# A deformable convolution, slice attention and an expert layer on one core: attention norm to GpSimd, picks and additions gathered at other slots

## Chip, cores and metric

The kernel runs on one core of a Trainium2 chip as one program with an instruction stream for each engine: TensorE (PE, weight loads as PEld), VectorE (DVE), ScalarE (ACT), GpSimd (POOL) and SyncE (SP), which issues most DMAs. The metric is device time in microseconds (us) of one execution; lower is better.

## What is computed

Four images of 32x32 positions and 128 channels pass through three residual blocks.

```python
x = x + conv(_gn(x))                  # deformable: 8 groups, 9 taps, bilinear sampling
t = _to_tokens(x)                     # 1024 tokens of 128 channels an image
t = t + attn(_ln_t(t))                # 8 heads, 32 slices, a temperature per token and head
t = t + ffn(_ln_t(t))                 # top 2 of 8 experts: 128 -> 512 -> gelu -> 128
```

Of the attention three pieces matter here. `_ln_t` is (t - mean) / sqrt(var + eps) over the channels. The temperature is 0.5 + clip(x_proj @ W_temp.T + b_temp, -0.4, 0.4), and the logits are divided by it. The result is added to t with an output bias b_out. Of the expert layer: each token's two expert rows are computed in an order sorted by expert, picked back into token order, and added to the token with their gate weights.

## The kernel before

The convolution is cut into 32 image-groups of 10 slots each, 80 slots an image; the 80 slots of image b's convolution are called stretch b. Every engine walks the same slots in program order and meets the others at semaphores. In a slot TensorE makes the `products` of a column matrix `xsb` and a row matrix `ysb` into PSUM (L1027); VectorE (`take`, L1786) or, at certain slots, ScalarE (the lift, L1437) copies them out as `asb`, which frees the PSUM bank. The products of slot n need the takes up to slot n-3. After the products of the first slot of a group of ten, TensorE makes the `contract` of the group before (L1043, 256 small matmuls), which needs all its copies; ScalarE copies that out (L1428), and one group later `project` (L1051) multiplies by the output weights. The matrices come from VectorE's x distances (L1751), ScalarE's edges and ramps (L1413, L1419), VectorE's y ramp (L1777), and GpSimd's y distances (L889) and `weigh` (L900, two 128x576 multiplies). The weigh made at slot n feeds the products of slot n+4. At slots 44 to 57 VectorE makes the y distances (L1760) in GpSimd's place.

Into these slots the rest is woven by tables. `PE_STEPS`, `ACT_STEPS` and `DVE_STEPS` (L74 to L84) give for each engine the slot of each step of the attention, the router and the sort of image b-1 in stretch b. Behind slot 79 the same count runs on for image b-2: slots 80 and up are slot 0 and up of the next stretch. Those carry the experts' tiles (slots 64 to 87), the picks and the additions:

```python
PICK_SLOT, PICK_SLOTS = 89, 24
ADD_SLOT, ADD_SLOTS = 143, 15
```

The 16 picks of an image (L864, GpSimd's indirect DMAs of 128 rows, issued by GpSimd and so in its queue) thus stand at slots 9 to 32 of stretch b+2, and the 16 additions (VectorE, L2087, 128x128, each waits for its pick) at slots 63 to 77 of that stretch. Stretch 2 has those of image 0, stretch 3 those of image 1. Image 2, called late, and image 3 have theirs in the tail behind slot 319, the picks of image 2 by numbers of their own (`LATE_PICK_SLOT`), image 3 with tables of its own (`ACT_LAST`, `DVE_LAST`).

The steps of the attention around the change, before: ScalarE makes the standard deviation (step "std", L1444) at slot 7; VectorE makes its reciprocal (L1843) and the norm of the eight token tiles (step "normalise", L1845, eight tensor_scalar 128x128) at slot 7 and adds the output bias (step "bout", L1850, 128x1024) at slot 8; TensorE turns the tiles (step "turn_tn", L1141, eight transposes) at slot 9, ScalarE copies them (step "tnT", L1447) at slot 9. At slot 11 TensorE makes the temperatures (step "temps", L1147), VectorE bounds them (L1854, L1856) and takes their reciprocals in halves at slots 12 and 14 (L1858, L1860). TensorE's first logits (L1163, slot 16) wait for the second half. GpSimd's second norm, `normalise_rows` at slot 38, has a multiply of 128x1024 (L838). The sort writes rows out with 16 indirect DMAs (L829) at slots 44 to 55, while VectorE makes the tiles' columns (steps "columns0" to "columns2", L2010 to L2019, L2022, L2027) at slots 44, 46 and 47.

`side` hands GpSimd its woven steps, `attend` holds those of the engines.

## Time and profile before

| | us |
|---|---|
| median of 3 runs | 1269.87 |
| lowest and highest of them | 1262.55, 1270.61 |
| profiled execution | 1256.5 |
| its span, first to last instruction | 1254.8 |

Some 1.7 us of the profiled execution lie around its span, and it ran 13.4 us below the median of the three. In it PE is busy for 77% of the span, DVE 66%, ACT 63% and POOL 53%. Positions in the span are in us from its start: the contract at slot 10 starts at 335.36 in stretch 1, 602.74 in stretch 2 and 874.64 in stretch 3, the last contract of stretch 3 at 1077.15, and the tail lies behind that. A row of the timeline is a run of equal instructions of one engine: start, duration, engine, line, operation, tiles, count, and in brackets how long the engine was idle before and what released it.

### The profile page before, as it was taken

Reading aid. Unit: us, or ns where it says so; the run is one execution under the profiler, and the core shown is the slowest. Engines: PE = TensorE matmul, PEld = TensorE weight load, DVE = VectorE, ACT = ScalarE, POOL = GpSimd, SP = SyncE. Lnnn points to the kernel's source line nnn. Section 1 sums busy time; section 2 is a strip of 40 time slices with the busy share of each in tenths; the row PEclk is TensorE's granted clock in tenths of the full one; section 3 lists DMA queues with packets and bytes.
Section 4 is the critical chain, followed back from the end, with each engine's and each line's share of the span. In section 5 each row is a group of like instructions: output and inputs, shape, how many; then the busy total and the mean of one; then the engine's idle time right before and its main releaser. Section 6 shows DMA issues by size and latency. Waiting matters only on the chain.

```text
span 1254.8 us, 50908 instructions
## 1 busy us (share of the span) xinstructions
PE 970.8 (77%) x22310; PEld 792.0 (63%) x22310; DVE 828.5 (66%) x1556; ACT 785.5 (63%) x1474; POOL 661.5 (53%) x627
## 2 busy tenths in 40 slices
PE   4477785877679776899788768997897767687974
PEld 3465664666547665787467656887476656467974
DVE  4876857676766876556766875667767758546444
ACT  2676774667566755786677675666767557345652
POOL 2665543465545567443666585444666675102374
PEclk9699797988889888999899788999998779898997
DMA  7803130132000133373111313553111330543713
GB/s 160 173 25 59 49 74 24 59 57 85 25 7 26 36 105 100 92 209 111 47 40 36 93 52 89 160 162 104 39 38 32 106 93 20 153 135 113 208 50 97
DMA packets 142782, 104.80 MB, mean 84 GB/s; under 512 B 43698, under 2 KB 125939, under 8 KB 142051
## 3 DMA queue, kind: packets, MB, share of 16 engines
q1 hardware_dynamic: 138242, 92.68, 26.9%
q0 software_dynamic: 4320, 8.86, 2.3%
q8 instruction: 178, 2.92, 1.0%
q14 instruction: 42, 0.34, 0.1%
HBM read 76.32 MB, written 25.19 MB: 81 GB/s over the span
## 4 chain that ended last, share of the span: by engine, by line
PE 53%; ACT 19%; DVE 16%; issue 6%; POOL 3%; DMA 2%; SPq 0%; DVEq 0%; POOLq 0%; ACTq 0%
PE ps L1043 14%; PE ps L1027 9%; ACT xsb L1419 7%; PE ps L1270 7%; PE ps L1283 6%; PE ps L1051 5%; DVE asb L1786 4%; ACT asb L1437 2%; ACT xsb L1413 2%; DVE ysb L1777 2%; ACT osp L1428 2%; PE ps L983 2%; PE ps L1163 2%; PE ps L1165 1%; PE ps L1202 1%
## 5 line engine op out<-in xcount | busy, mean ns | idle before, releaser
L900 POOL TENSOR_TENSOR ysb<-ysb,rw 128x576 f32<-128x576 f32 x300 | 338.9, 1151 | 333.4 <-DVE ysb L1777 332.9
L1027 PE MATMUL ps<-xsb,ysb 64*64 64x96 f32 x11008 | 324.6, 268 | 105.8 <-DVE asb L1786 35.7
L1027 PEld LDWEIGHTS ps<-xsb,ysb 64*64 64x64 f32 x11008 | 275.3, 148 | 165.7 <-issue 80.2
L1419 ACT ACTIVATE xsb<-xsb,pick 128x576 f32<-128x576 f32 (+1 forms) x480 | 337.7, 752 | 5.2
L1786 DVE COPY asb<-ps 128x960 f32<-128x960 f32 (+1 forms) x208 | 216.6, 1045 | 110.9 <-PE ps L1043 102.9
L1043 PE MATMUL ps<-asb,vd 32*32 32x258 f32 x8192 | 182.3, 388 | 17.5 <-issue 9.1
L1428 ACT ACTIVATE osp<-ps 128x258 f32<-128x258 f32 x128 | 43.0, 444 | 238.3 <-PE ps L1043 238.3
L889 POOL TENSOR_TENSOR ysb<-rw,count 128x576 f32<-128x576 f32 (+1 forms) x122 | 140.6, 1153 | 72.3 <-PE ps L1027 71.9
L1043 PEld LDWEIGHTS ps<-asb,vd 32*32 32x32 f32 x8192 | 123.0, 103 | 66.4 <-issue 34.2
L1511 ACT ACTIVATE region<-ps,b_col 128x128 f32<-128x128 f32 x368 | 105.3, 371 | 70.8 <-PE ps L1270 70.5
L1751 DVE TENSOR_TENSOR xsb<-rw,ps 128x576 f32<-128x576 f32 (+1 forms) x150 | 108.3, 722 | 47.1 <-PE ps L1027 45.2
L1777 DVE SCALAR_TENSOR_TENSOR ysb<-ysb,ps 128x576 f32<-128x576 f32 (+1 forms) x158 | 113.8, 720 | 0.0
L1413 ACT ACTIVATE xsb<-xsb 128x576 f32<-128x576 f32 (+1 forms) x160 | 105.7, 661 | 4.7 <-DVE xsb L1751 4.6
L1437 ACT ACTIVATE asb<-ps 128x768 f32<-128x768 f32 x112 | 93.9, 838 | 11.6 <-PE ps L1027 11.4
L1051 PE MATMUL ps<-outw,osp 128*128 128x128 f32 x512 | 77.3, 313 | 8.5 <-issue 5.7
L1051 PEld LDWEIGHTS ps<-outw,osp 128*128 128x128 f32 x512 | 70.9, 222 | 13.7 <-issue 9.5
L1270 PE MATMUL ps<-region,ring 128*128 128x128 f32 x488 | 71.2, 290 | 8.7 <-DVE region L2037 3.5
L1795 DVE TENSOR_TENSOR x_tok<-x_tok,ps 128x1024 f32<-128x1024 f32 x31 | 37.7, 1217 | 60.4 <-PE ps L1051 60.4
L1270 PEld LDWEIGHTS ps<-region,ring 128*128 128x128 f32 x488 | 60.7, 195 | 18.5 <-issue 10.4
L1283 PE MATMUL ps<-ring,region 128*128 128x128 f32 x488 | 66.9, 282 | 1.6 <-DVE region L2055 1.3
L1283 PEld LDWEIGHTS ps<-ring,region 128*128 128x128 f32 x488 | 61.6, 198 | 2.4 <-issue 1.6
L864 POOL DMA_INDIRECT picked<-expert_rows,row_no x48 | 48.7, 1015 | 26.0 <-DMA expert_rows<-region 15.3
(311 smaller groups left out, 1215.7 us busy)
## 6 DMA issues: line engine op xcount, KB each, us to landing
ring<-in_L_ffn_W SPq DMA_DIRECT2D x122, 256.0 KB, 3.3
vd<-group_values SPq DMA_DIRECT2D x128, 128.0 KB, 2.6
set_rows<-ring SPq DMA_DIRECT2D x4, 1376.0 KB, 6.3
rw<-set_rows SPq DMA_DIRECT2D x30, 172.0 KB, 3.8
group_values<-region SPq DMA_DIRECT2D x32, 128.0 KB, 3.5
asb<-in_L_ffn_W SPq DMA_DIRECT2D x16, 256.0 KB, 5.5
region<-sorted_rows SPq DMA_DIRECT2D x6, 512.0 KB, 5.2
expert_rows<-region SPq DMA_DIRECT2D x6, 512.0 KB
```

Source lines behind the costliest of these rows:

```text
L889: pl.tensor_tensor(ysb[:, ch % DEPTH, 0:sets, NU - 1, :], rows_of(ig)[:, 1, first:first + sets].rearrange("p (s o) -> p s o", o=1) .broadc ...
L900: pl.tensor_tensor(ysb[:, ch % DEPTH, 0:sets, u, :], ysb[:, ch % DEPTH, 0:sets, NU - 1, :], rows_of(ig)[:, 2 + u, first:first + sets].rear ...
L1027: last = pe.matmul(ps[64 * j:64 * j + 64, bank + i, NV * GRID * q:NV * GRID * (q + 1)], ysb[rows, ch % DEPTH, col, :, :].rearrange("p u y ...
L1043: last = pe.matmul(ps[32 * jc:32 * jc + 32, j, 0:NI * AM], vd[rows, ig % 2, x, :], asb[rows, x, :, :].rearrange("p i n -> p (i n)"), start ...
L1051: last = pe.matmul(pcol(project_bank(ig), t), osp[:, ig % 2, t // 4, t // 2 % 2, t % 2 * P:(t % 2 + 1) * P], outw[:, ig % G, :], start=Tru ...
L1270: last = pe.matmul(ps[:, hidden_bank(b, i), j * P:(j + 1) * P], ring_part(b, i, 0)[:, j * P:(j + 1) * P], turned_rows(b, i), start=True, s ...
L1283: last = pe.matmul(ps[:, expert_bank(b, i), 0:C], hT[:, i % 2, j, :], ring_part(b, i, 1)[:, j * P:(j + 1) * P], start=(j == 0), stop=(j == ...
L1413: act.activation(away, away, ACT.Relu, bias=1.0, scale=-1.0).then_inc(s.x_within, 1)
L1419: act.activation(xsb[:, ch % DEPTH, 0:sets, v, :], xsb[:, ch % DEPTH, 0:sets, NV - 1, :], ACT.Relu, bias=pick[:, v:v + 1], scale=-1.0).the ...
L1437: act.activation(asb[:, :, :, first:first + m].rearrange("p x i m -> p i x m"), ps[:, bank:bank + 2, 0:GRID * m].rearrange("p i (m x) -> p ...
L1777: dve.scalar_tensor_tensor(v, v, 0.0, units.rearrange("p (o q) -> p o q", o=1) .broadcast_to([P, sets, GRID]), ALU.max, ALU.min).then_inc( ...
L1786: dve.tensor_copy(asb[:, :, :, first:first + m].rearrange("p x i m -> p i x m"), ps[:, bank:bank + 2, 0:GRID * m].rearrange("p i (m x) -> ...
```

## The change

Five things move; what is computed stays.

1. For images 0 to 2 GpSimd makes the norm: a new function `centre_rows`, called behind the weigh of slot 6, subtracts the mean (128x1024), multiplies by the reciprocal (128x1024) and adds the output bias (128x1024). VectorE keeps the reciprocal of slot 7 alone. Image 3 stays on VectorE.
2. The steps around it shift: ScalarE's "std" from slot 7 to 6 and its "tnT" from 9 to 10; TensorE's "turn_tn" from 9 to 10 and "temps" from 11 to 12; VectorE's "temps" from 11 to 12 and its first reciprocal from 12 to 13, its second stays at 14.
3. The columns of the tiles go from slots 44, 46, 47 to 49, 51, 53 (images 0 to 2).
4. The picks of images 0 and 1 go from 24 slots at 9 to 32 to 15 slots at 57 to 71 of the same stretch.
5. Their additions go from 15 slots at 63 to 77 to 7 slots at 72 to 78; late image 2's in the tail are packed into 7 slots likewise. The store of a finished image follows one slot later.

The diff, with the table of steps cut to two of its lines and the semaphore's name in the list of events left out:

```diff
-DVE_STEPS = {3: ("stats",), 7: ("normalise",), 8: ("bout",), 11: ("temps",), 12: ("recip0",), 14: ("recip1",),
+DVE_STEPS = {3: ("stats",), 7: ("normalise",), 12: ("temps",), 13: ("recip0",), 14: ("recip1",),
...
-NORMAL_SLOT = 38
+CENTRE_SLOT, NORMAL_SLOT = 7, 38
...
-PICK_SLOT, PICK_SLOTS = 89, 24
-ADD_SLOT, ADD_SLOTS = 143, 15
+PICK_SLOT, PICK_SLOTS = 137, 15
+ADD_SLOT, ADD_SLOTS = 152, 7
...
+            def centre_rows(b):
+
+                pl.wait_ge(s.values_stored, 16 * G * B)
+                pl.wait_ge(s.rows_stored, 16 * B)
+                pl.wait_ge(s.ln_recip, b + 1)
+                if b:
+                    pl.wait_ge(s.xn_ready, b)
+                x1 = image(b)
+                pl.tensor_tensor(tn_tok, x1, f_mv[:, :, 0:1].broadcast_to([P, NT, C]), ALU.subtract).then_inc(s.centred, 1)
+                pl.wait_ge(s.centred, b + 1)
+                pl.tensor_tensor(tn_tok, tn_tok, f_r[:, :].rearrange("p (t o) -> p t o", o=1).broadcast_to([P, NT, C]),
+                                 ALU.mult).then_inc(s.tile_normalised, 1)
+                pl.tensor_tensor(x1, x1, boutb_b[:, :].rearrange("p (o c) -> p o c", o=1).broadcast_to([P, NT, C]),
+                                 ALU.add).then_inc(s.bout_added, 1)
...
                 for b_, at in (works(b, slot) if b < B else tail_works(slot)):
+                    if at == CENTRE_SLOT and b_ < B - 1:
+                        centre_rows(b_)
...
-                    chain(s.ln_recip, dve.reciprocal(f_r[:, :], f_sd[:, :]), b + 1)
+                    dve.reciprocal(f_r[:, :], f_sd[:, :]).then_inc(s.ln_recip, 1)
+                    if b < B - 1:
+                        return
+                    dve.wait_ge(s.ln_recip, b + 1)
```

What this does to the order of the instructions is shown at four places. In the changed file the lines stand lower: weigh is L918, GpSimd's y distances L907, the picks L880, the take L1804, the x distances L1769, the y ramp L1795, the additions L2108.

GpSimd at slots 4 to 9 of stretch 2, before: weighs and y distances, then the first picks.

```order
L900 TENSOR_TENSOR ysb<-ysb,rw 128x18x32 x2
L889 TENSOR_TENSOR ysb<-rw,count 128x18x32
L900 TENSOR_TENSOR ysb<-ysb,rw 128x18x32 x2
L889 TENSOR_TENSOR ysb<-rw,count 128x16x32
L900 TENSOR_TENSOR ysb<-ysb,rw 128x18x32 x2
L864 DMA picked<-expert_rows,row_no 128x128 x2
L889 TENSOR_TENSOR ysb<-rw,count 128x16x32
```

The same place in the changed kernel, with the three operations of `centre_rows`.

```order
L918 TENSOR_TENSOR ysb<-ysb,rw 128x18x32 x2
L843 TENSOR_TENSOR region<-x_tok,f_mv 128x1024
L845 TENSOR_TENSOR region<-region,f_r 128x1024
L847 TENSOR_TENSOR x_tok<-x_tok,boutb_b 128x1024
L907 TENSOR_TENSOR ysb<-rw,count 128x18x32
L918 TENSOR_TENSOR ysb<-ysb,rw 128x18x32 x2
L907 TENSOR_TENSOR ysb<-rw,count 128x16x32
L918 TENSOR_TENSOR ysb<-ysb,rw 128x18x32 x2
```

The three operations stand behind a weigh and ahead of the y distances that followed it; no pick follows.

VectorE at slots 11 to 14 of stretch 2, before: the take of products, the two bounds of the temperatures, the first reciprocal, one slot's x distances, y ramp and take, the second reciprocal.

```order
L1786 COPY asb<-ps 128x2x32x15
L1854 TENSOR_SCALAR region<-ps,btemp_col 128x512
L1856 TENSOR_SCALAR region<-region 128x512
L1858 RECIPROCAL region<-region 128x256
L1751 TENSOR_TENSOR xsb<-rw,ps 128x16x32
L1777 SCALAR_TENSOR_TENSOR ysb<-ysb,ps 128x16x32
L1786 COPY asb<-ps 128x2x32x15
L1860 RECIPROCAL region<-region 128x256
```

The same place in the changed kernel.

```order
L1804 COPY asb<-ps 128x2x32x15
L1875 TENSOR_SCALAR region<-ps,btemp_col 128x512
L1877 TENSOR_SCALAR region<-region 128x512
L1769 TENSOR_TENSOR xsb<-rw,ps 128x16x32
L1795 SCALAR_TENSOR_TENSOR ysb<-ysb,ps 128x16x32
L1804 COPY asb<-ps 128x2x32x15
L1879 RECIPROCAL region<-region 128x256
L1881 RECIPROCAL region<-region 128x256
```

Both reciprocals now follow the take of the later slot; the two bounds stand where they stood on VectorE, while on TensorE the matmuls that they wait for are one slot later, behind the products of another slot.

GpSimd at slots 60 to 66 of stretch 3, before: weighs and y distances by turns.

```order
L900 TENSOR_TENSOR ysb<-ysb,rw 128x18x32 x2
L889 TENSOR_TENSOR ysb<-rw,count 128x16x32
L900 TENSOR_TENSOR ysb<-ysb,rw 128x16x32 x2
L889 TENSOR_TENSOR ysb<-rw,count 128x18x32
L900 TENSOR_TENSOR ysb<-ysb,rw 128x16x32 x2
L889 TENSOR_TENSOR ysb<-rw,count 128x18x32
L900 TENSOR_TENSOR ysb<-ysb,rw 128x18x32 x2
```

The same place in the changed kernel, with the picks.

```order
L918 TENSOR_TENSOR ysb<-ysb,rw 128x18x32 x2
L880 DMA picked<-expert_rows,row_no 128x128 x2
L907 TENSOR_TENSOR ysb<-rw,count 128x16x32
L918 TENSOR_TENSOR ysb<-ysb,rw 128x16x32 x2
L880 DMA picked<-expert_rows,row_no 128x128 x2
L907 TENSOR_TENSOR ysb<-rw,count 128x18x32
L918 TENSOR_TENSOR ysb<-ysb,rw 128x16x32 x2
L880 DMA picked<-expert_rows,row_no 128x128 x2
L907 TENSOR_TENSOR ysb<-rw,count 128x18x32
```

Two picks now stand between each weigh and the next y distances.

VectorE at slots 74 to 79 of stretch 3, before: takes, additions and y ramp.

```order
L1786 COPY asb<-ps 128x2x32x12
L2087 SCALAR_TENSOR_TENSOR x_tok<-picked,g_w,x_tok 128x128
L1777 SCALAR_TENSOR_TENSOR ysb<-ysb,ps 128x16x32
L1786 COPY asb<-ps 128x2x32x15
L2087 SCALAR_TENSOR_TENSOR x_tok<-picked,g_w,x_tok 128x128
L1786 COPY asb<-ps 128x2x32x12
L2087 SCALAR_TENSOR_TENSOR x_tok<-picked,g_w,x_tok 128x128
L1786 COPY asb<-ps 128x2x32x12
L2087 SCALAR_TENSOR_TENSOR x_tok<-picked,g_w,x_tok 128x128 x2
L1786 COPY asb<-ps 128x2x32x12 x3
```

The same place in the changed kernel.

```order
L2108 SCALAR_TENSOR_TENSOR x_tok<-picked,g_w,x_tok 128x128 x2
L1795 SCALAR_TENSOR_TENSOR ysb<-ysb,ps 128x16x32
L1804 COPY asb<-ps 128x2x32x15
L2108 SCALAR_TENSOR_TENSOR x_tok<-picked,g_w,x_tok 128x128 x3
L1804 COPY asb<-ps 128x2x32x12
L2108 SCALAR_TENSOR_TENSOR x_tok<-picked,g_w,x_tok 128x128 x2
L1804 COPY asb<-ps 128x2x32x12
L2108 SCALAR_TENSOR_TENSOR x_tok<-picked,g_w,x_tok 128x128 x2
L1804 COPY asb<-ps 128x2x32x12
L2108 SCALAR_TENSOR_TENSOR x_tok<-picked,g_w,x_tok 128x128 x3
L1804 COPY asb<-ps 128x2x32x12 x2
```

The additions of slots 63 to 71 are gone from ahead of this, and two or three stand where one stood.

## Rows read from the trace of the kernel before

**Rows 1.** The page: chain by engine; the products of TensorE with their waits.
```profile
PE 53%; ACT 19%; DVE 16%; issue 6%; POOL 3%; DMA 2%; SPq 0%; DVEq 0%; POOLq 0%; ACTq 0%
...
L1027 PE MATMUL ps<-xsb,ysb 64*64 64x96 f32 x11008 | 324.6, 268 | 105.8 <-DVE asb L1786 35.7
```

**Rows 2.** Timeline, norm of image 1: start us, us, engine, line, [idle before <- releaser].
```profile
593.31 2.27 POOL L900 TENSOR_TENSOR ysb<-ysb,rw 128x576 f32<-128x576 f32 x2 [2.50 <-DVE ysb L1777]
...
594.65 3.67 DVE L1845 TENSOR_SCALAR region<-x_tok,f_mv,f_r 128x128 f32<-128x128 f32 x8
...
598.37 1.09 PE L1141 MATMUL ps<-ident,region 128*128 128x128 f32 x8 [4.06 <-DVE region L1845]
...
602.74 4.64 PE L1043 MATMUL ps<-asb,vd 32*32 32x258 f32 x212 [0.27 <-ACT asb L1437]
```

**Rows 3.** Groups by line: TensorE's turns of the normed tiles, four images.
```profile
L1141 PE MATMUL ps<-ident,region 128*128 128x128 f32 x32 | 7.0, 391 | 18.1 <-DVE region L1845 18.1
```

**Rows 4.** Timeline: GpSimd's 128x1024 multiply, VectorE beside it; the norm of image 3.
```profile
966.96 1.92 POOL L838 TENSOR_TENSOR region<-region,norms 128x1024 f32<-128x1024 f32 x1
...
965.95 3.01 DVE L1963 TENSOR_TENSOR chosen<-count,top_f 128x64 f32<-128x64 f32 x2
...
1091.12 2.13 DVE L1845 TENSOR_SCALAR region<-x_tok,f_mv,f_r 128x128 f32<-128x128 f32 x8
```

**Rows 5.** Timeline, image 1's temperatures, and a contract without them (437.80).
```profile
437.80 1.72 PE L1027 MATMUL ps<-xsb,ysb 64*64 64x96 f32 x72 [1.03 <-ACT osp L1428]
...
609.02 1.06 PE L1147 MATMUL ps<-region,wtc 128*32 128x512 f32 x8
...
609.19 1.16 DVE L1786 COPY asb<-ps 128x960 f32<-128x960 f32 x1 [5.33 <-PE ps L1043]
...
612.38 1.75 DVE L1858 RECIPROCAL region<-region 128x256 f32<-128x256 f32 x1
...
616.26 1.74 DVE L1860 RECIPROCAL region<-region 128x256 f32<-128x256 f32 x1
...
618.06 2.07 PE L1163 MATMUL ps<-region,wc 128*128 128x512 f32 x2 [0.24 <-DVE region L1860]
```

**Rows 6.** Timeline, POOL at the sort of image 0.
```profile
456.53 2.26 POOL L900 TENSOR_TENSOR ysb<-ysb,rw 128x576 f32<-128x576 f32 x2 [1.12 <-DVE ysb L1777]
```

**Rows 7.** Timeline, POOL: two picks of image 0; slots 57 to 72 of stretch 2, first and shortest gap.
```profile
607.38 1.01 POOL L864 DMA_INDIRECT picked<-expert_rows,row_no  x1
...
608.70 0.95 POOL L864 DMA_INDIRECT picked<-expert_rows,row_no  x1 [0.30 <-issue]
...
615.36 2.05 POOL L900 TENSOR_TENSOR ysb<-ysb,rw 128x512 f32<-128x512 f32 x2 [3.29 <-DVE ysb L1777]
...
762.72 2.27 POOL L900 TENSOR_TENSOR ysb<-ysb,rw 128x576 f32<-128x576 f32 x2 [3.95 <-DVE ysb L1777]
...
790.89 2.32 POOL L900 TENSOR_TENSOR ysb<-ysb,rw 128x576 f32<-128x576 f32 x2 [2.17 <-DVE ysb L1777]
```

**Rows 8.** Groups by line: all additions. Timeline, stretch 2: one on VectorE beside GpSimd.
```profile
L2087 DVE SCALAR_TENSOR_TENSOR x_tok<-picked,g_w,x_tok 128x128 f32<-128x128 f32 x64 | 25.5, 427 | 16.7 <-DMA picked<-expert_rows,row_no 9.3 <-DMA picked<-token_rows 7.4
...
787.58 1.29 DVE L2087 SCALAR_TENSOR_TENSOR x_tok<-picked,g_w,x_tok 128x128 f32<-128x128 f32 x1
```

**Rows 9.** Timeline, end of stretch 3: POOL and PE.
```profile
1040.99 2.15 POOL L900 TENSOR_TENSOR ysb<-ysb,rw 128x512 f32<-128x512 f32 x2 [3.16 <-DVE ysb L1777]
...
1049.77 2.32 POOL L900 TENSOR_TENSOR ysb<-ysb,rw 128x576 f32<-128x576 f32 x2 [0.40 <-DVE ysb L1777]
...
1053.64 2.32 POOL L900 TENSOR_TENSOR ysb<-ysb,rw 128x576 f32<-128x576 f32 x2 [0.39 <-DVE ysb L1777]
...
1069.67 2.15 POOL L900 TENSOR_TENSOR ysb<-ysb,rw 128x512 f32<-128x512 f32 x2 [0.90 <-DVE ysb L1777]
...
1072.04 0.89 PE L1027 MATMUL ps<-xsb,ysb 64*64 64x96 f32 x32 [0.44 <-POOL ysb L900]
...
1077.15 4.00 PE L1043 MATMUL ps<-asb,vd 32*32 32x258 f32 x188
```

More of the change, by code:

```diff
@@ L72 @@
 TURN_SLOT, JOIN_SLOT = 10, 12
-PE_STEPS = {9: ("turn_tn",), 11: ("temps",), 16: ("logits0",), 17: ("logits1",), 18: ("logits2",), 19: ("logits3",),
+PE_STEPS = {10: ("turn_tn",), 12: ("temps",), 16: ("logits0",), 17: ("logits1",), 18: ("logits2",), 19: ("logits3",),
             21: ("turn_e0",), 23: ("turn_e1",), 25: ("sums",), 26: ("eid",), 27: ("M",), 28: ("out",),
@@ L77 @@
             43: ("ranks",), 44: ("turn_gate",), 45: ("b2",)}
-ACT_STEPS = {7: ("std",), 9: ("tnT",), 16: ("logits0",), 17: ("logits1",), 18: ("logits2",), 19: ("logits3", "exp0"),
+ACT_STEPS = {6: ("std",), 10: ("tnT",), 16: ("logits0",), 17: ("logits1",), 18: ("logits2",), 19: ("logits3", "exp0"),
              21: ("e0", "exp1"), 23: ("e1",), 25: ("sums",), 27: ("M",),
              31: ("std1",), 33: ("std2",), 35: ("xt",), 38: ("exp",), 42: ("xn",), 44: ("gateT",)}
-DVE_STEPS = {3: ("stats",), 7: ("normalise",), 8: ("bout",), 11: ("temps",), 12: ("recip0",), 14: ("recip1",),
+DVE_STEPS = {3: ("stats",), 7: ("normalise",), 12: ("temps",), 13: ("recip0",), 14: ("recip1",),
              16: ("logits0",), 17: ("logits1", "max0"), 18: ("logits2",), 19: ("logits3", "max1"),
@@ L84 @@
              32: ("normalise1",), 36: ("second", "top"), 40: ("gates",), 43: ("rows",),
-             44: ("columns0",), 45: ("b2",), 46: ("columns1",), 47: ("columns2",)}
-ACT_LAST = {**ACT_STEPS, 5: ("std",), 7: (), 15: ("warm",), 20: ("exp1",), 19: ("logits3", "exp0"), 21: ("e0",)}
-DVE_LAST = {**DVE_STEPS, 6: ("normalise",), 7: (), 12: ("recip0", "recip1"), 14: (), 34: ("second", "normalise2"), 36: ("top",)}
-NORMAL_SLOT = 38
+             45: ("b2",), 49: ("columns0",), 51: ("columns1",), 53: ("columns2",)}
+ACT_LAST = {**ACT_STEPS, 5: ("std",), 6: (), 15: ("warm",), 20: ("exp1",), 19: ("logits3", "exp0"), 21: ("e0",)}
+DVE_LAST = {**DVE_STEPS, 44: ("columns0",), 46: ("columns1",), 47: ("columns2",), 49: (), 51: (), 53: (),
+            6: ("normalise",), 7: (), 8: ("bout",), 12: ("temps", "recip0", "recip1"), 13: (), 14: (), 34: ("second", "normalise2"), 36: ("top",)}
+CENTRE_SLOT, NORMAL_SLOT = 7, 38
 WEIGHT_SLOT = 45
@@ L118 @@
 projected half_projected half_added conv_added
-ln_chain ln_stats ln_std ln_recip tile_normalised tn_turned tnT_copied
+ln_chain ln_stats ln_std ln_recip centred tile_normalised tn_turned tnT_copied
 temps_summed scale_chain rtemp_ready bout_added logits_summed logits_biased logits_done
```

## The prediction

> **What bounds the kernel now.** I read the page first, for the engines, then the chain of waits, then the timeline at each place that the change touches. On the chain TensorE holds 53%, ScalarE 19%, VectorE 16% and GpSimd 3% [rows 1]: TensorE sets the pace, but it stops at places, and its products waited 35.7 us for VectorE's takes [rows 1]. No engine is the bound everywhere, so what each edit is worth is read at its own place: which wait ends last there. The places are the norm (slots 7 to 10), the temperatures (11 to 16), the sort (44 to 56) and the end of a stretch (57 to 79).
>
> **The norm.** Before the change VectorE's eight norms of image 1 run from 594.65 for 3.67 us, TensorE waits 4.06 us and turns at 598.37, and the contract starts at 602.74 [rows 2]. Over the four images that wait is 18.1 us [rows 3]. Alone, without work on GpSimd, the same eight took 2.13 us [rows 4]. After the change GpSimd's subtract and multiply make the norm. The nearest row is its multiply of the same 128x1024 at slot 38, 1.92 us [rows 4]. They can't start before the weigh of slot 6 is done, at 593.31 + 2.27 = 595.6 [rows 2], so the tiles are normed at 595.6 + 2 x 1.92 + 0.1 = 599.5, 1.2 us later than before (598.3). But TensorE now turns one slot later, and VectorE's next take is not held behind 3.67 us of norm, so the products of slot 9 are made during the wait. Behind the turn stand one slot's products instead of two: 599.6 + 1.1 (turn) + 1.1 (products) = 601.8 for the contract against 602.74. I take 0.9 us gained an image, 2.7 us for three. The bias add, another 1.92, holds GpSimd until 601.4; the y distances behind it (1.16) then end at 602.6, and the next weigh, before at 601.73, is 0.9 us late. It feeds products behind the contract, which cover it. The ends: all of the 4.06 gained, -12.2 us for three; GpSimd's operations at 3.0 us each, as long as VectorE's two small ones beside its multiply took (L1963) [rows 4], +1.2 an image, +3.6.
>
> The trace has 1.92 us for this multiply on GpSimd [rows 4]. The Trainium skill (GPSIMD Engine Reference, section 3.1) gives 4497 ns on GpSimd for an addition of 2048 elements a partition, 2293 ns on VectorE, and the rule to leave elementwise work to VectorE. By it, scaled to 1024 elements, an estimate of 2.25 us, the norm would be ready 0.7 us later and this term -0.2 an image; the row is shorter, and I go by it.
>
> **The temperatures.** Let T be the end of a contract, 609.1. Before, TensorE makes the temperatures at once (609.02), VectorE takes, bounds, makes both reciprocals with one slot's distances, ramp and take between them, and the second ends at 616.26 + 1.74 = 618.0, T + 8.9; the logits start on it at 618.06 [rows 5]. VectorE has no idle time in this, so it sets the length. After, the matmuls of the temperatures stand behind another slot's products. These start at T + 1.0, as behind a contract without temperatures [rows 5], and take 0.9, a slot's 32 of them in a row [rows 9]. With 1.06 for the temperatures VectorE can begin to bound at T + 3.1; its take ends at T + 1.2, and no other work stands between. Then 2.1 us for the bounds (612.38 less the take's end at 610.3), 2.1 for distances, ramp and take (616.26 less 614.13), and 3.5 for the two reciprocals [rows 5]: T + 10.8. The logits come 1.9 us later, and their chain behind them has TensorE, ScalarE and VectorE waiting for each other in turn, so it is not caught up. Three images: +5.8 us. The ends: +1.0 each if the products start at T, +2.5 each if the next take is also late: +3 to +7.5. Below nothing is excluded, as the same VectorE work stands ahead of the second reciprocal and starts later.
>
> **The columns.** At slot 46 GpSimd waited 1.12 us for VectorE's y ramp [rows 6], which stood behind the columns; from there GpSimd runs weighs and sort DMAs without a gap to the end of the sort. That wait goes, GpSimd starts about 1.0 earlier and TensorE with it; where the columns land, VectorE waits for GpSimd anyway. Three images: -3.0 us (ends -3.5 and 0).
>
> **The picks.** Where they were they cost nothing: after two of them GpSimd still idled 3.29 us, waiting for VectorE [rows 7], so their removal gains nothing there. Where they go they cost 0.95 + 0.30 = 1.25 us each of GpSimd's queue [rows 7]. In stretch 2, slots 57 to 72, GpSimd has seven gaps, the first 3.95 us and the shortest 2.17 [rows 7], and two picks (2.5) fit all but that one. The additions there stand beside a TensorE that experts' tiles keep busy; one took 1.29 us on VectorE beside GpSimd where the mean is 0.43 [rows 8], and slots 72 to 78 hold 16 where they held seven. I take +0.5 us (ends 0 and +4).
>
> In stretch 3 there are no tiles, and GpSimd is tight: two weighs start 3.87 us apart with 0.39 idle [rows 9]. Two picks between them don't fit. From the weigh at 1040.99 (slot 62) on GpSimd has seven weighs at 2.2 (15.5), five y distances at 1.16 (5.8) and eleven picks at 1.25 (13.8) to the end of the weigh of slot 74: 1040.99 + 35.1 = 1076.1, against 1069.67 + 2.15 = 1071.8 before [rows 9]. The products of slot 78 followed that weigh at 1072.04, and the last contract at 1077.15 [rows 9]; both move by 4.3 us. On VectorE nine additions leave the slots before 72, which helps nothing if GpSimd is the bound, and the denser ones behind cost 0.2. So +4.5 us (ends +2, if GpSimd's earlier gaps take more, and +9, if additions and weighs slow each other).
>
> **The tail.** Late image 2's 16 additions are packed into 7 slots, up to one more a slot at 0.43 [rows 8], some 1 us late for the tiles; its store goes out earlier by about as much. GpSimd's queue of picks and scatters there keeps its order. I take 0 (ends -2 and +2).
>
> **The sum.** -2.7 + 5.8 - 3.0 + 0.5 + 4.5 + 0 = +5.1 us, against the profiled execution's 1256.5: 1261.6. That execution lies 13.4 us below the median of the three runs, 1269.87, on whose scale the forecast is 1275.0.
>
> **The rivals.** *Relief of VectorE wins.* The norm waits of 18.1 us in all [rows 3] lose the three of about 4.1, and the columns their 3.0, while TensorE has work enough at slot 12 to hide the later temperatures: -12.2 - 3.0 = -15.2, so 1254.7. For it speaks that 3.67 us of VectorE work per image go where TensorE waited for just that; against it, that GpSimd cannot be done before 599.5, and that the logits waited for VectorE's last reciprocal.
>
> *The end of stretches 2 and 3 is the bound (slower).* The place is slots 57 to 79. Its price is the picks as above plus additions at 1.29 [rows 8] instead of 0.43 us: 16 x 0.86 = 14 us in stretch 3, of which GpSimd's lateness covers about half, 7, and 4 in stretch 2; with 5.1 that is +16, so 1286. It decides from the point where additions beside weighs or picks take about 0.8 each. For it speaks [rows 8]; against it, that 16 additions now stand mostly behind the last picks. The trace shows VectorE's L1963 at 3.01 us for two small operations while GpSimd multiplied [rows 4]. The Trainium skill (GPSIMD Engine Reference, section 1) says that GpSimd shares its SBUF interface with VectorE and that instructions with two SBUF inputs contend; the additions have two, and by that rule they would be long beside every weigh. The rows agree in part.
>
> *The terms cancel.* GpSimd makes up its picks in the gaps of the contract and the takes set the end of stretch 3 as before (+1 instead of +4.5), and the temperatures cost +1.0 an image: -2.7 + 3 - 3 + 1.5 = -1, so 1269.
>
> **Chances.** The forecast 0.45, cancelling terms 0.17, VectorE's relief 0.19, the slower rival 0.19. A measurement tells about 1%, 12.7 us: faster needs less than 1257.2, which most of the relief case reaches (0.15) and a little of the others (0.02); slower needs more than 1282.6, which the slower rival reaches mostly (0.15) and the forecast's upper end (0.04). That leaves 0.64 for no change. The forecast's own range, from the ends of its terms, is 1266 to 1284; the range to hold 8 in 10 reaches into the rivals, 1257 to 1288.
>
> **What would show it.** Right: the turns of image 1 start about 1 us later than at 598.37 and the contract about 1 us earlier; 10.8 us instead of 8.9 from the contract's end to the first logits; no idle time of GpSimd ahead of the weigh at slot 46; in stretch 3 GpSimd without gaps from slot 64 to 74 and the last contract some 4 us later than its neighbours alone would put it. Wrong: turns that follow no wait, additions of over 0.8 us in stretch 3, or gaps left on GpSimd there.

## The result and the profile after

The changed kernel takes 1284.77 us in the median of four runs against 1267.14 us of the kernel before beside it: ratio 1.0133, 95% interval 1.0089 to 1.0178. A later group of six runs gave 1281.99 against 1265.65, ratio 1.0118 (1.0069 to 1.0167). It is slower by 15 to 18 us; the forecast was slower by 5. Ratios leave out the executions that took over 1.5% longer than the fastest of their kernel; medians hold all.

The profiled execution of the changed kernel took 1285.46 us, close to its median, while that of the kernel before (1256.5) lay 11 below its own. So the two traces differ by 29 us where the medians differ by 18, and a stage that differs between them needs a third trace. The page first: the chain by engine, and the products with their waits.

```profile
PE 51%; ACT 18%; DVE 15%; issue 7%; POOL 6%; DMA 3%; SPq 1%; DVEq 0%; POOLq 0%; ACTq 0%
...
L1045 PE MATMUL ps<-xsb,ysb 64*64 64x96 f32 x11008 | 335.2, 273 | 113.0 <-DVE asb L1804 43.2
```

Against [rows 1] GpSimd's share of the chain doubles from 3 to 6%, and the products wait 43.2 us for VectorE's takes instead of 35.7.

The norm of image 1 (start, duration, engine, line, idle before and its releaser):

```profile
598.03 2.27 POOL L918 TENSOR_TENSOR ysb<-ysb,rw 128x576 f32<-128x576 f32 x2 [2.50 <-DVE ysb L1795]
...
600.26 1.90 POOL L843 TENSOR_TENSOR region<-x_tok,f_mv 128x1024 f32<-128x1024 f32 x1
...
602.24 1.90 POOL L845 TENSOR_TENSOR region<-region,f_r 128x1024 f32<-128x1024 f32 x1
...
604.10 2.35 POOL L847 TENSOR_TENSOR x_tok<-x_tok,boutb_b 128x1024 f32<-128x1024 f32 x1
...
604.20 1.97 PE L1159 MATMUL ps<-ident,region 128*128 128x128 f32 x8 [3.30 <-POOL region L845]
...
606.09 1.88 PE L1045 MATMUL ps<-xsb,ysb 64*64 64x96 f32 x40
...
607.90 5.53 PE L1061 MATMUL ps<-asb,vd 32*32 32x258 f32 x212
```

GpSimd's subtract and multiply take 1.90 us each behind the weigh, and TensorE turns on the second one after 3.30 us of idle time, where it waited 4.06 for VectorE [rows 2]. Behind the turn stand 40 products instead of 72. But the turn takes 1.97 us instead of 1.09. From the weigh's start to the contract's it is 607.90 - 598.03 = 9.87 us, against 602.74 - 593.31 = 9.43 before: nothing gained at this image. The 1.09 was the exception, though. In the same trace of the kernel before the turn of image 2 took 1.97 us, as did that of image 0:

```profile
869.40 1.97 PE L1141 MATMUL ps<-ident,region 128*128 128x128 f32 x8 [4.05 <-DVE region L1845]
```

There the weigh starts at 864.34 and the contract at 874.64, so it is 10.30 us against 9.87 after (10.06 against 9.86 at image 0): with both turns slow, the norm on GpSimd gains 0.2 to 0.4 us.

The temperatures of image 1, from TensorE's matmuls to the second logits:

```profile
616.86 1.06 PE L1165 MATMUL ps<-region,wtc 128*32 128x512 f32 x8
...
618.00 0.75 DVE L1875 TENSOR_SCALAR region<-ps,btemp_col 128x512 f32<-128x512 f32 x1 [1.61 <-PE ps L1165]
...
618.78 0.43 DVE L1877 TENSOR_SCALAR region<-region 128x512 f32<-128x512 f32 x1
...
623.17 1.69 DVE L1881 RECIPROCAL region<-region 128x256 f32<-128x256 f32 x1
...
624.92 2.07 PE L1181 MATMUL ps<-region,wc 128*128 128x512 f32 x2 [2.38 <-DVE region L1881]
...
630.50 2.07 PE L1181 MATMUL ps<-region,wc 128*128 128x512 f32 x2
```

The contract ended at 615.1, so the logits start 9.8 us behind it instead of 8.9 [rows 5]. The second bound takes 0.43 us here. Before, it took 1.31, beside GpSimd's y distances, which had started just ahead of it:

```profile
611.02 1.05 POOL L889 TENSOR_TENSOR ysb<-rw,count 128x512 f32<-128x512 f32 x1 [1.36 <-PE ps L1027]
...
611.04 1.31 DVE L1856 TENSOR_SCALAR region<-region 128x512 f32<-128x512 f32 x1
```

Behind the logits' start each row of two matmuls takes 2.07 us where one at the upper level of the clock takes 1.12 (rows of `columns_only` below). The windows show why: TensorE's busy time (first after the length), then PEld, VectorE, ScalarE, GpSimd, then the granted clock as a share of the upper level, the DMA share and GB/s, in pieces of 4 us, the kernel before first.

```profile
613.00:617.00 4.00, 1.29 (x55) 1.10 (x49) 4.00 (x5) 3.94 (x7) 1.65 (x2) 0.95 0.02 4
617.00:621.00 4.00, 3.75 (x25) 1.31 (x19) 3.27 (x4) 1.92 (x3) 3.83 (x5) 0.62 0.08 20
621.00:625.00 4.00, 3.32 (x45) 1.51 (x48) 2.89 (x4) 2.14 (x4) 3.81 (x4) 1.00 0.20 60
```

The same place in the changed kernel.

```profile
622.00:626.00 4.00, 1.62 (x30) 0.86 (x22) 4.00 (x5) 2.91 (x5) 1.78 (x2) 0.74 0.00 0
626.00:630.00 4.00, 4.00 (x32) 1.57 (x34) 1.38 (x3) 0.96 (x2) 3.16 (x3) 0.50 0.16 45
630.00:634.00 4.00, 3.99 (x17) 1.19 (x12) 2.73 (x4) 1.07 (x2) 1.95 (x2) 0.50 0.01 3
634.00:638.00 4.00, 3.99 (x36) 1.92 (x36) 2.06 (x3) 2.75 (x4) 1.48 (x2) 0.55 0.00 0
638.00:642.00 4.00, 3.32 (x37) 1.43 (x38) 2.27 (x4) 2.03 (x3) 0.18 (x1) 1.00 0.00 0
```

Before, TensorE is busy for 1.29 us of four, the clock falls to 0.62 in the next piece and is back at 1.00 behind it. After, it is busy for 1.62 of four, and then the clock stays at 0.50, the 1.2 GHz level, for over 8 us.

The end of stretch 3, GpSimd, VectorE and TensorE:

```profile
1082.95 1.05 POOL L907 TENSOR_TENSOR ysb<-rw,count 128x512 f32<-128x512 f32 x1
...
1083.95 2.27 POOL L918 TENSOR_TENSOR ysb<-ysb,rw 128x576 f32<-128x576 f32 x2
...
1086.37 0.98 POOL L880 DMA_INDIRECT picked<-expert_rows,row_no  x1 [0.16 <-issue]
...
1088.91 0.94 POOL L880 DMA_INDIRECT picked<-expert_rows,row_no  x1 [0.30 <-issue]
...
1093.33 2.15 POOL L918 TENSOR_TENSOR ysb<-ysb,rw 128x512 f32<-128x512 f32 x2 [2.40 <-DVE ysb L1795]
...
1097.69 2.15 POOL L918 TENSOR_TENSOR ysb<-ysb,rw 128x512 f32<-128x512 f32 x2 [2.21 <-DVE ysb L1795]
...
1091.44 0.61 DVE L2108 SCALAR_TENSOR_TENSOR x_tok<-picked,g_w,x_tok 128x128 f32<-128x128 f32 x2 [3.64 <-DMA picked<-expert_rows,row_no]
...
1094.23 1.40 DVE L2108 SCALAR_TENSOR_TENSOR x_tok<-picked,g_w,x_tok 128x128 f32<-128x128 f32 x2
...
1096.42 0.60 DVE L2108 SCALAR_TENSOR_TENSOR x_tok<-picked,g_w,x_tok 128x128 f32<-128x128 f32 x2
...
1094.37 1.56 PE L1045 MATMUL ps<-xsb,ysb 64*64 64x96 f32 x32 [3.90 <-DVE asb L1804]
...
1105.44 3.54 PE L1069 MATMUL ps<-outw,osp 128*128 128x128 f32 x16
...
1108.92 4.01 PE L1061 MATMUL ps<-asb,vd 32*32 32x258 f32 x188
```

From the weigh of slot 62, at 1061.31, to the last pick GpSimd goes from weigh to picks to weigh without a gap. Then it idles 2.40 and 2.21 us ahead of its last two weighs, which wait for VectorE's y ramps. The first additions on VectorE wait 3.64 us for a transfer: the last pick, issued at 1088.91. Behind it TensorE waits 3.90 us for a take, and its products then take 1.56 us for 32 instead of 0.89 [rows 9]; the granted clock from 1094 to 1104 is 0.50, where it was 1.00 at the same place before (1067 to 1077). The last contract starts at 1108.92, against 1077.15.

The starts of the contracts in the timelines cut each trace into stages. In us, the kernel before and the changed one (two executions):

| stage | before | after | after again |
|---|---|---|---|
| slot 10 to 20, stretch 1 (temperatures and logits of image 0) | 36.1 | 38.6 | 40.5 |
| the same, stretch 2 | 35.0 | 40.2 | 38.6 |
| the same, stretch 3 | 33.6 | 43.1 | 36.2 |
| slot 60 to 70, stretch 3 | 26.7 | 31.1 | 32.1 |
| slot 70 to the last contract | 21.2 | 29.7 | 28.5 |
| last contract to the end | 177.6 | 174.8 | 174.5 |

### The profile page after: what moved, and what is told of

It reads as the page before. It is cut to its first block, busy times and chain, and to the rows that moved or that the text cites. A ratio compares the mean times of both kernels' runs of the same rounds, so it can differ in the third digit from the quotient of the medians.

```text
span 1283.7 us, 50895 instructions
## 1 busy us (share of the span) xinstructions
PE 995.4 (78%) x22310; PEld 804.1 (63%) x22310; DVE 809.3 (63%) x1529; ACT 785.5 (61%) x1474; POOL 678.4 (53%) x636
## 3 DMA queue, kind: packets, MB, share of 16 engines
q1 hardware_dynamic: 138242, 92.68, 26.6%
## 4 chain that ended last, share of the span: by engine, by line
PE 51%; ACT 18%; DVE 15%; issue 7%; POOL 6%; DMA 3%; SPq 1%; DVEq 0%; POOLq 0%; ACTq 0%
PE ps L1061 14%; PE ps L1045 11%; ACT xsb L1437 6%; PE ps L1288 5%; PE ps L1069 5%; PE ps L1301 4%; DVE asb L1804 3%; ACT asb L1455 2%; PE ps L1181 2%; POOL picked L880 2%; ACT xsb L1431 2%; DVE ysb L1795 2%; ACT osp L1446 2%; PE ps L1183 2%; DMA ring<-in_L_ffn_W 2%
## 5 line engine op out<-in xcount | busy, mean ns | idle before, releaser
L918 POOL TENSOR_TENSOR ysb<-ysb,rw 128x576 f32<-128x576 f32 x300 | 338.3, 1149 | 334.9 <-DVE ysb L1795 334.4
L1045 PE MATMUL ps<-xsb,ysb 64*64 64x96 f32 x11008 | 335.2, 273 | 113.0 <-DVE asb L1804 43.2
L1045 PEld LDWEIGHTS ps<-xsb,ysb 64*64 64x64 f32 x11008 | 283.6, 152 | 180.3 <-issue 86.1
L1804 DVE COPY asb<-ps 128x960 f32<-128x960 f32 (+1 forms) x208 | 216.0, 1042 | 112.8 <-PE ps L1061 104.1
L1061 PE MATMUL ps<-asb,vd 32*32 32x258 f32 x8192 | 185.9, 395 | 15.9 <-issue 10.0
L907 POOL TENSOR_TENSOR ysb<-rw,count 128x576 f32<-128x576 f32 (+1 forms) x122 | 140.6, 1152 | 78.4 <-PE ps L1045 78.2
L1769 DVE TENSOR_TENSOR xsb<-rw,ps 128x576 f32<-128x576 f32 (+1 forms) x150 | 108.3, 722 | 69.3 <-PE ps L1045 68.1
L1795 DVE SCALAR_TENSOR_TENSOR ysb<-ysb,ps 128x576 f32<-128x576 f32 (+1 forms) x158 | 113.6, 719 | 1.2 <-POOL ysb L907 1.2
L1813 DVE TENSOR_TENSOR x_tok<-x_tok,ps 128x1024 f32<-128x1024 f32 x31 | 37.7, 1217 | 60.7 <-PE ps L1069 60.6
L880 POOL DMA_INDIRECT picked<-expert_rows,row_no x48 | 47.7, 993 | 27.0 <-DMA expert_rows<-region 15.1
```

Of the source, the lines that this page charges most:

```text
L907: pl.tensor_tensor(ysb[:, ch % DEPTH, 0:sets, NU - 1, :], rows_of(ig)[:, 1, first:first + sets].rearrange("p (s o) -> p s o", o=1) .broadc ...
L918: pl.tensor_tensor(ysb[:, ch % DEPTH, 0:sets, u, :], ysb[:, ch % DEPTH, 0:sets, NU - 1, :], rows_of(ig)[:, 2 + u, first:first + sets].rear ...
L1045: last = pe.matmul(ps[64 * j:64 * j + 64, bank + i, NV * GRID * q:NV * GRID * (q + 1)], ysb[rows, ch % DEPTH, col, :, :].rearrange("p u y ...
L1061: last = pe.matmul(ps[32 * jc:32 * jc + 32, j, 0:NI * AM], vd[rows, ig % 2, x, :], asb[rows, x, :, :].rearrange("p i n -> p (i n)"), start ...
L1795: dve.scalar_tensor_tensor(v, v, 0.0, units.rearrange("p (o q) -> p o q", o=1) .broadcast_to([P, sets, GRID]), ALU.max, ALU.min).then_inc( ...
L1804: dve.tensor_copy(asb[:, :, :, first:first + m].rearrange("p x i m -> p i x m"), ps[:, bank:bank + 2, 0:GRID * m].rearrange("p i (m x) -> ...
```

## Experiments

Each kernel was timed in twelve runs beside the kernel before on the same chip (`after_again`: six). The kernels were not all timed together, so they are compared by their ratios to the kernel before.

**Which part costs.** Four kernels undo or make parts of the change.

`columns_only`, the kernel before with the tile columns moved:

```diff
-             44: ("columns0",), 45: ("b2",), 46: ("columns1",), 47: ("columns2",)}
+             45: ("b2",), 49: ("columns0",), 51: ("columns1",), 53: ("columns2",)}
```

> The kernel before with the tile columns at slots 49, 51 and 53 alone. By the first theory (the change's loss comes from late temperatures and from the picks at the end of a stretch, the columns bring about 1 us a stretch): 2 to 4 us faster than before, ratio 0.997 to 0.999, and no idle time of GpSimd ahead of the weigh at slot 46. If the columns do nothing (another wait takes the place): ratio 0.999 to 1.002.

Measured: 1266.11 us, ratio 0.9966 (0.9937 to 0.9995). The weigh at slot 46 of stretch 1 waits 0.21 us instead of 1.12 [rows 6]:

```profile
456.43 2.26 POOL L900 TENSOR_TENSOR ysb<-ysb,rw 128x576 f32<-128x576 f32 x2 [0.21 <-DVE ysb L1777]
```

`picks_adds_only`, the kernel before with picks and additions moved:

```diff
-PICK_SLOT, PICK_SLOTS = 89, 24
-ADD_SLOT, ADD_SLOTS = 143, 15
+PICK_SLOT, PICK_SLOTS = 137, 15
+ADD_SLOT, ADD_SLOTS = 152, 7
```

> The kernel before with the picks at slots 57 to 71 and the additions at 72 to 78 alone. First theory: the first addition waits for the landing of the last pick, VectorE and then TensorE stop with it at the end of stretch 3, TensorE comes back at its lower clock: 8 to 13 us slower, ratio 1.006 to 1.010, all of it in the last two groups of stretch 3. Rival (the loss is the norm and the temperatures, the picks cost only the 4 us of GpSimd's queue): 3 to 5 us slower. Rival (picks and additions carry it all): 16 to 18 us slower.

Measured: 1280.69 us, ratio 1.0083 (1.0046 to 1.0120), by its middle in the window of the first theory; the interval reaches neither rival. Of this trace the stage from slot 60 to 70 of stretch 3 takes 32.6 us, that behind it 28.2.

`picks_adds_back`, the changed kernel with the opposite edit:

> The changed kernel with picks and additions back at slots 9 to 32 and 63 to 77; norm on GpSimd, later steps and later columns stay. First theory: 4 to 10 us slower than before, lost between the contract at slot 10 and the next one, where TensorE runs at its lower clock. Rival (picks and additions carry it all): 1 to 5 us faster, from the columns.

Measured: 1272.72 us, ratio 0.9999 (0.9959 to 1.0039), between the two forecasts: neither was met. Its three stages of the temperatures take 38.6, 38.8 and 38.4 us. Against `columns_only` the norm and the later steps cost 0.3%, some 4 us, which the two intervals don't tell from nothing. So picks and additions carry most of the loss, the norm with its steps by the middles some 4 us, and the columns give 4 back. The parts sum to 1.0082; the changed kernel was at 1.0118 and 1.0133, so 5 to 6 us may be an effect of the parts on each other. The intervals don't settle that.

`temps_back`, the same with the temperatures at slot 11 again (the norm stays on GpSimd):

```diff
-PE_STEPS = {10: ("turn_tn",), 12: ("temps",), ...
+PE_STEPS = {10: ("turn_tn",), 11: ("temps",), ...
...
-DVE_STEPS = {3: ("stats",), 7: ("normalise",), 12: ("temps",), 13: ("recip0",), 14: ("recip1",),
+DVE_STEPS = {3: ("stats",), 7: ("normalise",), 11: ("temps",), 12: ("recip0",), 14: ("recip1",),
```

> As picks_adds_back, and the temperatures again at slot 11 with the first reciprocal at 12; the norm stays on GpSimd and the turn at slot 10. First theory (the late temperatures cost TensorE its clock): 2 to 6 us faster than before. Rival (GpSimd's norm is what costs, through the wait ahead of the turn): as slow as picks_adds_back.

Measured: 1268.89 us, ratio 0.9980 (0.9951 to 1.0008), stages of 34.9, 39.0 and 34.3 us. The middle falls in what the first theory gave, but the interval reaches `picks_adds_back`; two of the three stages speak more clearly.

**Late temperatures or low clock.** The stage falls to the low clock at times without any late step. In the trace of `columns_only`, whose temperatures stand as before, it stays there in stretch 3 (first two rows), while in stretch 2 it is back after the first two matmuls (last two rows):

```profile
892.71 2.08 PE L1163 MATMUL ps<-region,wc 128*128 128x512 f32 x2
...
898.28 2.08 PE L1163 MATMUL ps<-region,wc 128*128 128x512 f32 x2
...
622.46 2.05 PE L1163 MATMUL ps<-region,wc 128*128 128x512 f32 x2 [0.18 <-DVE region L1860]
...
624.45 1.12 PE L1165 MATMUL ps<-region,head_pick 32*128 32x512 f32 x2
```

The stages take 40.4 and 34.8 us. Over eight kernels with the temperatures at slot 11 and nothing repeated (24 such stages) the mean is 36.0 us, and six stages are over 38.3. With the temperatures at slot 12 (twelve stages: both executions of the changed kernel, `picks_adds_back`, `late_temps_ahead`) it is 39.2, with eleven of twelve over 38.3. Of the sixteen matmuls of a stage's logits 4.3 run at the low level in the mean with the temperatures at slot 11, and 8.6 with them at slot 12. In the profiled execution of the kernel before the three stages sum to 104.7 us where three means make 108: some 3 of its 11 us below the median.

`late_temps_busy` is `picks_adds_back` with TensorE's idle time ahead of the logits filled by four repeats of a matmul:

```diff
                     if i == 0:
+                        if woven:
+                            for again in range(4):
+                                pe.matmul(ps[:, bank_of(b, 6), :], wc[:, 0:P], tnT[:, 0:512], start=True, stop=True)
                         pe.wait_ge(s.rtemp_ready, b + 1)
```

> As picks_adds_back, with the first matmul of the first logits made four more times ahead of the wait for the reciprocals (TensorE's idle 2.4 us filled, the result unchanged). First theory (the late temperatures cost through TensorE's lower clock): the stage from the contract at slot 10 to the next falls from 38.5 us to 35 to 36.5 at images 0 to 2, 6 to 9 us less in all than picks_adds_back: ratio to before 0.993 to 0.996. Rival (the longer chain itself costs): the stage stays at 38 us or grows, ratio 0.999 to 1.003.

Measured: 1270.74 us, ratio 1.0010 (0.9982 to 1.0038). The logits run at the upper level, and the stages fall to 36.2, 36.2 and 35.7 us as forecast:

```profile
625.49 3.70 PE L1174 MATMUL ps<-region,wc 128*128 128x512 f32 x8
...
629.02 1.02 PE L1184 MATMUL ps<-region,wc 128*128 128x512 f32 x2
...
629.97 1.12 PE L1186 MATMUL ps<-region,head_pick 32*128 32x512 f32 x2
```

But the whole is no faster. The repeats (first row) take 3.70 us where 2.4 were idle; the stages' lengths include that. In the stage from slot 70 to 80 of stretch 1 the same trace has one wait of 3.7 us for expert weights, where `picks_adds_back` waited 1.1:

```profile
PE ps L1291 <- DMA ring<-in_L_ffn_W: 3.7, 1, 3.7
```

That stage took 43.3 us against 37.7, which takes back 5.6 of the 7.7 us that the three stages of the temperatures are shorter. Why the weights are waited for there is open.

`columns_busy`, the same repeats on `columns_only`:

> As columns_only, with the same four matmuls. First theory: the stage, 35 us in most and 40 in some executions, stays at 34 to 35: 1 to 4 us faster than columns_only, ratio to before 0.993 to 0.996, the fastest of the kernels so far. Rival: no change, 0.996 to 0.999.

Measured: 1274.76 us, ratio 1.0036 (1.0007 to 1.0065), slower than `columns_only`: there TensorE idled only 0.18 us ahead of the logits (row of 622.46), so the repeats are a delay, and its stages take 39.0, 37.9 and 36.5 us. This trace too waits for expert weights from slot 70 to 80 of stretch 1, 3.2 us, and that stage takes 41.6 us against 38.4 in `columns_only`.

`late_temps_ahead` moves the one real matmul that needs no reciprocals ahead of the wait in `picks_adds_back`, and repeats nothing:

```diff
                     if i == 0:
+                        if woven:
+                            pe.matmul(ps[:, bank_of(b, 6), :], wc[:, 0:P], tnT[:, 0:512], start=True, stop=True)
                         pe.wait_ge(s.rtemp_ready, b + 1)
...
-                    pe.matmul(ps[:, bank, :], wc[:, h * P:(h + 1) * P], tnT[:, c * 512:(c + 1) * 512],
-                              start=True, stop=True)
+                    if i or not woven:
+                        pe.matmul(ps[:, bank, :], wc[:, h * P:(h + 1) * P], tnT[:, c * 512:(c + 1) * 512],
+                                  start=True, stop=True)
```

> As picks_adds_back (late temperatures, norm on GpSimd), with the first matmul of the first logits made ahead of the wait for the reciprocals, nothing repeated: the open question of late_temps_busy, whose stage fell to 36 us without the whole getting faster. If TensorE's idle time ahead of the logits is what costs: the stage falls from 38.6 to 36 to 37 us and the whole is 3 to 6 us faster than picks_adds_back, ratio to before 0.995 to 0.998. If shortening it by one matmul is too little for the clock, or the loss comes back elsewhere: stage 38 to 39 or a ratio of 0.999 to 1.002.

Measured: 1266.42 us, ratio 0.9997 (0.9971 to 1.0023), stages of 38.9, 39.8 and 39.1 us.

```profile
621.55 1.12 PE L1173 MATMUL ps<-region,wc 128*128 128x512 f32 x2
...
624.00 1.12 PE L1186 MATMUL ps<-region,head_pick 32*128 32x512 f32 x2 [1.32 <-DVE region L1884]
...
626.87 2.08 PE L1184 MATMUL ps<-region,wc 128*128 128x512 f32 x2 [0.83 <-DVE region L1890]
```

1.32 us of idle time are left ahead of the second row, and the clock falls all the same (last row). What follows from these: with the temperatures late, TensorE mostly starts the logits at the upper level (eleven of twelve stages) and falls to the low one some matmuls later. The slow matmuls take 4.3 us more a stage than at the upper level, with the temperatures at slot 11 it is 2.1; that makes 2.1 of the 3.2 us by which the stage is longer, and the start of the logits, 0.8 to 0.9 us later in most stages, makes most of the rest. Filling the whole wait keeps the clock; that this makes the kernel faster is not shown.

**Why picks and additions cost.** `adds_packed` is the kernel before with the additions alone moved:

```diff
-ADD_SLOT, ADD_SLOTS = 143, 15
+ADD_SLOT, ADD_SLOTS = 152, 7
```

> The kernel before with the additions at slots 72 to 78 alone, the picks where they were. First theory (the first addition's wait for the last pick is what costs): 0 to 2 us slower, no stop of VectorE ahead of the first addition in stretch 3. Rival (sixteen additions in seven slots, beside weighs, cost it): 5 to 10 us slower.

Measured: 1269.64 us, ratio 1.0003 (0.9971 to 1.0035), in the window of the first theory. VectorE adds without a stop, but in this trace the last stage of stretch 3 takes 26.6 us instead of 21.2:

```profile
1077.90 0.63 DVE L2087 SCALAR_TENSOR_TENSOR x_tok<-picked,g_w,x_tok 128x128 f32<-128x128 f32 x2
...
1085.08 1.65 DVE L2087 SCALAR_TENSOR_TENSOR x_tok<-picked,g_w,x_tok 128x128 f32<-128x128 f32 x3
...
1083.23 1.56 PE L1027 MATMUL ps<-xsb,ysb 64*64 64x96 f32 x32 [1.49 <-DVE asb L1786]
...
1090.43 1.56 PE L1027 MATMUL ps<-xsb,ysb 64*64 64x96 f32 x32 [1.02 <-DVE asb L1786]
...
1091.92 3.78 PE L1051 MATMUL ps<-outw,osp 128*128 128x128 f32 x16
```

From 1077.0 to 1092.0 VectorE has no idle time, and the last five products each wait for one of its takes. It makes sixteen additions in the stage, in 6.3 us, where eight took 2.7; three of them took 1.65 us beside a weigh (row of 1085.08) and 0.87 without. So the last product starts 21.4 us behind the stage's start (1090.43 less 1069.05) instead of 18.4. From 1083 to 1095 the granted clock is 0.50, where it was 1.00 at the same place before: the last product takes 1.56 us instead of 0.89, and `project` 3.78 instead of 2.05. 2.9 + 0.7 + 1.7 make 5.3 of the 5.4 us. The stage ahead, freed of the other eight additions, is 1.8 us shorter.

`picks_two_sooner` has the additions packed and the picks at slots 55 to 69:

```diff
-PICK_SLOT, PICK_SLOTS = 89, 24
-ADD_SLOT, ADD_SLOTS = 143, 15
+PICK_SLOT, PICK_SLOTS = 135, 15
+ADD_SLOT, ADD_SLOTS = 152, 7
```

> As picks_adds_only, with the picks two slots sooner, at 55 to 69. First theory: the last pick lands some 3 to 5 us sooner against the first addition, the stop of 3.6 us and the lower clock behind it go: 2 to 5 us slower than before instead of 10. Rival (the picks in GpSimd's queue between the weighs cost it): still 8 to 11 us slower.

Measured: 1277.02 us, ratio 1.0064 (1.0032 to 1.0096), nearer to the rival. VectorE's first additions, which no longer wait, and GpSimd behind a weigh:

```profile
1082.20 0.83 DVE L2087 SCALAR_TENSOR_TENSOR x_tok<-picked,g_w,x_tok 128x128 f32<-128x128 f32 x2
...
1066.60 2.28 POOL L900 TENSOR_TENSOR ysb<-ysb,rw 128x576 f32<-128x576 f32 x2
...
1069.03 0.98 POOL L864 DMA_INDIRECT picked<-expert_rows,row_no  x1 [0.16 <-issue]
...
1070.32 0.95 POOL L864 DMA_INDIRECT picked<-expert_rows,row_no  x1 [0.30 <-issue]
```

The two stages of stretch 3 in the four kernels, in us:

| | slot 60 to 70 | slot 70 to the last contract |
|---|---|---|
| before | 26.7 | 21.2 |
| adds_packed | 24.9 | 26.6 |
| picks_two_sooner | 31.0 | 26.4 |
| picks_adds_only | 32.6 | 28.2 |

Packed additions cost 5.4 in the last stage and give 1.8 in the one ahead; the picks between the weighs cost 6.1; the wait for the last pick costs 1.6 and 1.8. These are differences of single traces. Over all fourteen traces the stage from slot 60 to 70 takes 24.9 to 30.7 us without picks in it (ten) and 31.0 to 32.6 with them (four), the last one 20.4 to 22.8 with the additions spread (nine) and 26.4 to 29.7 with them packed (five): both costs stand clear of the scatter, but the 6.1 rests on one trace of `adds_packed`, the shortest of the ten. In the times the picks carry the loss: with the additions packed the kernel is at 1.0003, and with the picks moved as well at 1.0064 and 1.0083. My first theory, which put it all on the wait for the last pick, was wrong.

**Whether the parts add.** `after_again` is the changed kernel unedited.

> The changed kernel once more, beside the runs of this group. If its parts add (picks and additions 1.008, norm, later steps and columns 1.000): ratio 1.006 to 1.010. If they hurt each other beyond their sum: 1.011 to 1.016, as in its first four runs.

Measured: 1281.99 us, ratio 1.0118 (1.0069 to 1.0167), in the second window by its middle and open to the first by its interval.

**A faster version.** `logits_ahead` is `columns_only` with the move of `late_temps_ahead`:

> As columns_only, with the first matmul of the first logits, which needs no reciprocal, made ahead of the wait for them instead of behind it, at images 0 to 2 (nothing repeated). First theory (TensorE's idle time ahead of the logits costs its clock): 1 to 4 us faster than columns_only, ratio to before 0.993 to 0.996. Rival (the chain through ScalarE and VectorE sets the stage): as columns_only, 0.996 to 0.999.

Measured: 1261.85 us, ratio 0.9969 (0.9942 to 0.9996), as `columns_only`: the matmul's move does nothing that these runs show.

`logits_ahead_late_packed` also packs late image 2's additions:

```diff
-                for m in share_of(slot, add_slot(b), ADD_SLOTS, TOP * NT):
+                for m in share_of(slot, add_slot(b), 7 if b == LATE else ADD_SLOTS, TOP * NT):
```

> As logits_ahead, with late image 2's additions alone packed into 7 slots in the tail, the one place where the change gained in the traces (some 1 to 2 us from the last contract to the end). First theory: 1 to 2 us faster than logits_ahead. Rival (the tail's difference is scatter between executions): the same as logits_ahead.

Measured: 1260.09 us, ratio 0.9949 (0.9919 to 0.9979). It is faster than both kernels, by some 6 us against before. Its lead over `logits_ahead` is within the intervals, and its trace's tail (176.0 us) is no shorter than that one's (174.6).

## Why the prediction was right or wrong

The direction and the range held (1284.77 in 1257 to 1288). The size did not: +5.1 forecast, 15 to 18 measured. The range held because it was widened into the slower rival; the forecast's own, 1266 to 1284, was passed.

- **The norm** (-2.7 forecast). GpSimd's operations were sized right (1.90 against 1.92; the bias add took 2.35). TensorE did wait less and turned 1.1 us later behind the weigh, where 1.2 were forecast. But turn and products behind it were taken at 1.1 us each from image 1, whose turn happened to run at the upper level. In 18 of 24 turns with the norm on VectorE, and in 14 of 18 with it on GpSimd, the turn took 1.97 or 1.96; with the norm on GpSimd 3.7 us then lie between the turn's start and the contract, instead of 2.2. Over the traces the stage that ends at the contract of slot 10 is some 1 us shorter in all three stretches together with the norm on GpSimd. The times of `temps_back` against `columns_only` show no gain (0.9980 and 0.9966). The Trainium skill (GPSIMD Engine Reference, section 3.1) led to an estimate of 2.25 us for the multiply; the trace has 1.90 here too, so the row was the better guide.
- **The temperatures** (+5.8). From the contract's end to the logits it is 0.9 us more at images 0 and 1, not 1.9: the second bound took 0.43 us instead of 1.3, with no operation of GpSimd beside it. At image 2 of this trace it is 2.3, in the second execution 0.9 again. The rest came from what had no term, TensorE's clock. In the stages it is 3.2 us an image; in the times, norm and temperatures together cost some 4 us, against +3.1 forecast.
- **The columns** (-3.0). Right: the idle time ahead of the weigh at slot 46 fell from 1.12 to 0.21 us, and the kernel gained 4.3 us with an interval of about 0.6 to 8. In the traces the stages from slot 40 to 60 are 61.8 us in the mean of ten traces with the columns moved, and 62.8 in four without: 1.0 an image, as forecast.
- **The picks in stretch 3** (+4.5). This is the step that failed: 12.9 us by the two stages of the table. That GpSimd would be late by 4.3 us was worked out right as a mechanism: from the start of slot 62's weigh to the end of slot 70's it is 24.9 us instead of 19.9, and the stages of single traces give 6.1. Two things were missing. The additions don't each wait for their pick, as the text ahead of the prediction says: the first waits for all sixteen (L2081), so the last pick's landing stopped VectorE for 3.64 us. And the packed additions, for which I took 0.2 us, delay the takes by 2.9 us and leave TensorE at its low clock behind them, another 2.4; less the 1.8 of the stage ahead that is 3.5. In the time of `adds_packed` alone it does not show (1.0003). A sign of being wrong came true with it: gaps left on GpSimd, 2.40 and 2.21 us, at slots 72 and 74.
- **The picks in stretch 2** (+0.5). The stages from slot 70 of stretch 2 to slot 10 of the next took 78.5 to 80.9 us in four traces with picks and additions moved and 76.1 to 78.0 in seven with both in their old place and nothing repeated: some 2 us by the means.
- **The tail** (0). 174.5 to 176.6 us with the additions packed, 174.6 to 177.8 without: no difference beyond scatter.
- **The slower rival** named the right place and nearly the right size (1286), with the wrong price: it put 14 us on additions of 1.29 us each. In stretch 3 pairs took 0.60 us without a weigh beside them, and 1.40 with one (1094.23 beside the weigh of 1093.33). The Trainium skill (GPSIMD Engine Reference, section 1) says that VectorE's instructions with two SBUF inputs contend with GpSimd; this pair agrees, but it makes 0.8 us, and with the three additions beside the next weigh 1.6, not 14.

## What to carry to other kernels

Before work is moved into an engine's gaps, look at each gap of the place, not at the engine's mean: picks and additions cost some 2 us in stretch 2 and 12.9 in stretch 3, and where the picks had stood GpSimd idled behind them. Read what a consumer's semaphore counts: one wait for a whole batch makes the last of the batch the first one's producer. And put TensorE's clock in the sum: an edit that makes TensorE wait at another place can slow the matmuls behind the wait, as the `project` of `adds_packed` at 3.78 us instead of 2.05. How much of that reaches the kernel's time was not settled here.
